# Attention's first pass: a shorter lead, shared slots in the projection stage, and the shift's chain in one step

### What does this kernel compute?

```python
qkv = layernorm(x) @ W_attn            # 16 query heads and 4 key heads of 16, 4 value heads of 64
q, k = rope(q), rope(k)
probs = softmax(q @ k.T / 4)           # 1024 x 1024 for each of 4 x 16 heads
x = x + concat(probs @ v) @ W_out + b_out
h = layernorm(x)
x = x + h @ W_base + b_base + (h @ A_s) @ B_s + top2_of_6_experts(h; A_r, B_r, W_router)
```

### Which lines change?

LEAD goes from 16 to 12, which is EARLY, so that no units and no double steps are needed between the projection stage and the loop. The first S2 (`scores(0)`) moves into the last round of the projection stage. In that stage an even unit takes the slot of the odd unit ahead of it, and the slots alternate by pairs; VectorE takes a maximum ahead of a tile's products. The shift's logarithm is taken at the end of step 3, and subtraction, both parts and the transpose stand at the head of step 4. Two fetches go behind the put of the second block's shift.

```diff
-LEAD = 16
+LEAD = 12
...
-            at_shift, at_split, at_turn = 0, 1, 2
+            at_shift, at_turn = 3, 4
...
             def unit(j):
-                return j // TPB, j % TPB // QUAD, j % QUAD, (bank_early if j < EARLY else bank_s1) + 2 * (j % 2)
+                bank = bank_early + 2 * ((j + 1) // 2 % 2) if j < EARLY else bank_s1 + 2 * (j % 2)
+                return j // TPB, j % TPB // QUAD, j % QUAD, bank
 
             def before(j):
-                return -1 if j in (EARLY, EARLY + 1) else j - 2
+                if j < EARLY:
+                    return j - 1 if j % 2 == 0 else j - 3
+                return j - 2 if j >= EARLY + 2 else -1
-            def asked(n):
-                first = EARLY + 2 + 2 * n
-                return (first, first + 1) if first < n + LEAD else (n + LEAD,) if n + LEAD < UNITS else ()
-            def settled(n):
-                return n - 1 if n < TPB else n
...
             @block.sync
                 fetch_q(sp, 3)
-                fetch_kv(sp, 2)
-                fetch_q(sp, 4)
...
                         put_shift(pb + 1)
+                    if pb == 0:
+                        fetch_kv(sp, 2)
+                        fetch_q(sp, 4)
...
             @block.gpsimd
+                    if kt == at_turn and pb + 1 < BLOCKS:
+                        new_shift(pb + 1)
+                        low_shift(pb + 1)
                     if kt > 0:
                         add_keys(n)
-                    if settled(n) % TPB == at_shift and pb + 1 < BLOCKS:
-                        new_shift(pb + 1)
-                    if settled(n) % TPB == at_split and pb + 1 < BLOCKS:
-                        low_shift(pb + 1)
...
             @block.vector
+                    if t - 1 in early_at:
+                        row_max(early_at.index(t - 1))
                     if t < TILES:
                         products(t)
...
-                    if t - 1 in early_at:
-                        row_max(early_at.index(t - 1))
...
-                for j in (EARLY, EARLY + 1):
-                    row_max(j)
                 for n in range(UNITS):
-                    for j in asked(n):
-                        row_max(j)
-                    if settled(n) % TPB == at_turn and pb + 1 < BLOCKS:
+                    if kt == at_turn and pb + 1 < BLOCKS:
                         turn_shift(pb + 1)
+                    if n + LEAD < UNITS:
+                        row_max(n + LEAD)
...
             @block.scalar
-                sum_exp(EARLY)
                 for n in range(UNITS):
+                    if kt == at_turn and pb + 1 < BLOCKS:
+                        high_shift(pb + 1)
                     probabilities(n)
-                    if settled(n) % TPB == at_shift and pb + 1 < BLOCKS:
-                        log_sum(pb + 1)
-                    if settled(n) % TPB == at_split and pb + 1 < BLOCKS:
-                        high_shift(pb + 1)
...
-                    if len(asked(n)) == 2:
-                        sum_exp(asked(n)[0])
-                    elif n + LEAD - 1 < UNITS and summed(n + LEAD - 1):
+                    if n + LEAD - 1 < UNITS and summed(n + LEAD - 1):
                         sum_exp(n + LEAD - 1)
+                    if kt == at_shift and pb + 1 < BLOCKS:
+                        log_sum(pb + 1)
...
             @block.tensor
+                    if t == TILES + 1:
+                        scores(0)
                     if t >= 2:
                         turn(t - 2)
...
-                for j in (EARLY, EARLY + 1):
-                    scores_max(j)
-                scores(0)
                 for n in range(UNITS):
-                    for j in asked(n):
-                        scores_max(j)
+                    if n + LEAD < UNITS:
+                        scores_max(n + LEAD)
```

### What did one profiled run look like?

How to read it: one execution, slowest core, us unless ns; L and a number is a source line. 1 busy time by engine, 2 the same in 40 slices (tenths; PEclk the granted TensorE clock), 3 DMA queues, 4 the chain that set the end, 5 groups by cost and what they waited for, 6 DMA issues and landing times. The chain is left out here.

```text
span 1208.7 us, 19576 instructions
## 1 busy us (share of the span) xinstructions
PE 1159.0 (96%) x5892; PEld 497.1 (41%) x5892; DVE 842.7 (70%) x1240; ACT 982.5 (81%) x2041; POOL 818.7 (68%) x844
## 2 busy tenths in 40 slices
PE   7877799999999999999999999999999999999897
PEld 6863223333333333333333333333333333333664
DVE  6787566777777777777777777777777777773586
ACT  4556788898989988999898888999889989898342
POOL 6863797677777777777776777777777777778320
PEclk9998999999999999999999999999999999999998
DMA  9934111111111111111111111111111111100011
GB/s 288 285 116 128 28 42 39 36 37 42 42 42 42 41 42 42 41 40 40 42 35 34 38 39 39 42 42 41 42 42 42 42 42 40 31 2 2 18 62 62
DMA packets 58361, 66.17 MB, mean 55 GB/s; under 512 B 25249, under 2 KB 35730, under 8 KB 58258
## 3 DMA queue, kind: packets, MB, share of 16 engines
q1 hardware_dynamic: 57566, 63.76, 18.8%
q10 hardware_dynamic: 692, 1.18, 0.3%
HBM read 49.17 MB, written 15.73 MB: 54 GB/s over the span
## 5 line engine op out<-in xcount | busy, mean ns | idle before, releaser
L689 DVE TENSOR_REDUCE negm<-ps 128x1 f32<-128x1024 f32 x512 | 626.1, 1223 | 283.5 <-PE ps L1055 283.5
L584 POOL TENSOR_TENSOR key_sums<-key_sums,probs 128x512 f32<-128x512 f32 x384 | 491.2, 1279 | 218.2 <-ACT probs L899 208.4
L899 ACT ACTIVATE probs<-ps 128x512 f32<-128x512 f32 x1024 | 559.0, 604 | 80.0 <-PE ps L1074 74.5
L1087 PE MATMUL ps<-probs,values 128*64 128x512 f32 x2048 | 552.2, 617 | 0.8 <-ACT probs L899 0.8
L845 ACT ACTIVATE ps<-ps,negm 128x1024 f32<-128x1024 f32 x256 | 279.7, 1093 | 3.9 <-DVE negm L689 3.9
L1055 PE MATMUL ps<-k,q 48*128 48x512 f32 x1024 | 257.5, 500 | 16.7 <-ACT ps L845 15.1
L1055 PEld LDWEIGHTS ps<-k,q 48*128 48x128 f32 x1024 | 96.0, 184 | 425.2 <-issue 247.0
L1074 PE MATMUL ps<-q,k 50*128 50x512 f32 x1024 | 209.3, 405 | 5.9 <-DMA q<-shift_rows 4.1
L1087 PEld LDWEIGHTS ps<-probs,values 128*64 128x64 f32 x2048 | 107.2, 135 | 160.2 <-ACT probs L899 94.4
L581 POOL TENSOR_TENSOR key_sums<-probs 128x512 f32<-128x512 f32 x64 | 81.7, 1277 | 65.5 <-ACT probs L899 55.6
L1111 PE MATMUL ps<-wo_h,late 128*128 128x256 f32 x512 | 122.8, 305 | 0.0
(11 more groups left out here) (89 smaller groups left out, 933.5 us busy)
## 6 DMA issues: line engine op xcount, KB each, us to landing
q<-qk_parts SPq DMA_DIRECT2D x384, 64.0 KB, 2.5
qk_parts<-late SPq DMA_DIRECT2D x16, 512.0 KB, 4.0
k<-qk_parts SPq DMA_DIRECT2D x62, 128.0 KB
q<-shift_rows SPq DMA_DIRECT2D x256, 2.0 KB
out_dram<-values SPq DMA_DIRECT2D x16, 256.0 KB, 2.1
k<-qk_parts SPq DMA_DIRECT2D x62, 64.0 KB
xs<-in_L_attn_x_dram SPq DMA_DIRECT2D x7, 512.0 KB, 6.6
probs<-in_x_dims_dram SPq DMA_DIRECT2D x5, 512.0 KB, 4.8
```

What stands on the lines that cost most here:

```text
L584: nc.gpsimd.tensor_tensor(total, total, new, ALU.add).then_inc(b_sum, 1)
L689: nc.vector.tensor_reduce(negm[:, pb % 4, j % TPB:j % TPB + 1], ps[:, bank:bank + 2, :], AX.XY, ALU.max, negate=True).then_inc(b_max, 1)
L899: nc.scalar.activation(probs[:, n % RING, h, :], ps[:, bank_scores(n, h), :], ACT.Exp).then_inc(b_exp2, 1)
L1087: mm = nc.tensor.matmul(ps[h * DV:(h + 1) * DV, bank_ctx, :], values[:, rows, g * DV:(g + 1) * DV], probs[:, n % RING, h, :], start=(kt == ...
```

### How fast was the old version?

| | |
|---|---|
| median of three runs | 1213.51 us |
| the profiled execution's own time | 1210.77 us |
| its span | 1208.7 us |
| TensorE busy | 1159.0 us, 96% |
| ScalarE busy | 982.5 us, 81% |
| VectorE busy | 842.7 us, 70% |
| GpSimd busy | 818.7 us, 68% |
| TensorE busy from 400 to 600 us | 200.00 of 200.00 us |
| granted clock from 100 to 110 us | 0.66 of full speed |

### Faster or slower?

New time over old: 1.0464, so slower.

The changed kernel takes 1268.89 us (median of four runs, 1268.08 to 1272.61) against 1213.32 us (four runs, 1213.0 to 1213.6). The ratio is 1.0464, 95% interval 1.0443 to 1.0486. It is slower by 55.6 us.

What follows compares the result with a forecast made beforehand. The prediction took TensorE to bound the steady part. Its terms, 53 + 8 + 1 - 5.5 - 3 - 4, summed to about +49 us, giving 1262 us, between 1240 and 1275.

Steps and rivals of the forecast that it cites:

- 0.9 us a block for the chain at the head of step 4, 53 us: Steady blocks: subtraction and copy delay step 4's exponentials, so TensorE stands about 0.9 us in each of 59 blocks, 53 us.
- The shorter lead as what makes it late: Shorter lead puts the next block's last maximum in step 3, ending at 516.67; exponentials start near 517.1, not 516.13.
- 2 us more in each of the four blocks in which GpSimd adds the bias, 8 us: First four blocks: GpSimd's 2.50 us bias precedes the subtraction, ScalarE already idles 1.37; about 2.0 us each, 8 in all.
- 1 us at the end for light steps lost: End of the kernel: twelve instead of sixteen light steps, 4 x (1.67 - 1.44), cost 1 us.
- 3 us from the early units' shared slots: Projection stage: the early units' shared slots give perhaps 3 us.
- 5.5 us from an earlier first context: Start: scores start once the shift's rows land at 102.67, first context was at 107.49; double steps go, about 5.5 us gained.
- 4 us from the two fetches behind the shift's put: Transfers moved behind the shift's remove most of a 4.12 us wait, 4 us gained.
- The other side, slack behind TensorE's modelled ends: Rival: ScalarE's wait for GpSimd falls into hidden TensorE slack, only the start counts, about 1203 us; chance of faster 0.06.

### Why was the prediction right, and where it missed?

The forecast was 1262 us, between 1240 and 1275, slower with a chance of 0.92; the time is 1268.9 us against 1213.3. The main cause is the one it named. A block has eight steps, 0 to 7; below, S1 is the first pass and the scores are the second. In the changed kernel ScalarE's copy of the shift stands ahead of step 4's exponentials and waits for GpSimd's subtraction, and TensorE, which is the bound, waits for the first of these exponentials to write the next scores. A block takes 16.59 us instead of 15.68, which makes 51.6 us over 55 blocks in the two traces; the medians are 55.6 us apart. With the copy alone moved behind the first exponential the kernel takes 1228.6 us, 40.3 us less (39.0 if each is taken against its own runs of the kernel before), and TensorE's wait for the exponentials falls from 52.1 to 1.5 us.

The steps of the forecast, one by one:

- **0.9 us a block for the chain at the head of step 4, 53 us.** Measured: 0.91 us more. Size and mechanism were right. The forecast had the last maximum, the subtraction and the copy set the start of the exponentials, 0.97 us later than before. Against the step's S1 matmul they start 0.95 us later (from 0.44 ahead to 0.51 behind), with the maximum's end at 503.87 and the subtraction at 503.95. The logarithm was left out of the forecast. It ends at 503.70, ahead of the maximum, so it does not set the time in the changed kernel. But it stands ahead of the same exponentials, and with the copy moved behind the first of them it holds TensorE up for the 0.21 us a block that stays. With the logarithm moved as well, the stretch from the S1 matmul to the block's key-sum matmul takes 1.58 us as before the change; it was 1.79 with the copy alone moved.
- **The shorter lead as what makes it late.** Only in part. With the lead left at sixteen and the chain put in step 4, the kernel takes 1261.7 us and blocks 16.34: 0.66 of the 0.91 us come from the place of the chain, whatever the lead, and 0.25 from the lead.
- **2 us more in each of the four blocks in which GpSimd adds the bias, 8 us.** Right, as far as it can be read. The intervals between key-sum matmuls that hold the waits of the third and fourth of these blocks are 19.48 and 19.66 us, and the two behind them, without bias, 17.52 and 17.07. In the kernel with only the fetches moved, where the clock does not fall there, they are 17.21, 17.25, 17.24 and 16.15. That is 5.9 us more in all; less 0.91 for each of the two blocks without bias, it is 4.1, or 2.0 for each with it, the fall of the clock included.
- **1 us at the end for light steps lost.** Too small: over the last three blocks the lag behind the kernel before grows from 55.0 to 60.5 us, where the forecast's terms make 1.9, this 1 us and one more chain of 0.9. The cause was not foreseen, and it can be read from the trace. In the last-but-one block GpSimd has the first set's reciprocal deviation in step 3, ahead of the subtraction, and so TensorE stands 2.01 us in the changed kernel:

```profile
1151.80 0.70 POOL L365 TENSOR_TENSOR rstd<-var_eps,neg_half 128x2 f32<-128x2 f32 x1
...
1153.01 0.20 POOL L555 TENSOR_TENSOR shift<-negm,lnden 128x8 f32<-128x8 f32 x1
...
1153.99 0.79 PE L1063 MATMUL ps<-q,k 50*128 50x512 f32 x2 [2.01 <-ACT probs L891]
```

  Around it, from 1140 to 1160 us, the granted clock is 0.85 of full speed, and the next interval, with light steps alone, takes 16.41 us where it was 14.70. What the clock alone costs here was not tried.
- **3 us from the early units' shared slots.** This term was mis-sized: alone they make the kernel 6.2 us faster (1205.8 against 1212.05), as S1's wait for ScalarE's sums falls from 15.1 to 5.3 us. In the changed kernel the last tile's products start at 91.68 instead of 98.34.
- **5.5 us from an earlier first context.** This step failed. The forecast took the end of the read's row, 102.67, for the landing of the first shift's rows, and the 4.8 us from there to the first context at 107.49 for room, with the slots' gain on top, 8.5 together. But that row is the issuing alone. The read's packets run to 103.53, and from the last of them to the first context it takes 3.96 us before and 3.88 after. The first context came 5.96 us earlier in all, no more than the read did (94.10 against 100.00). And the read was held: TensorE now stands 4.17 us for these rows. Their put was issued at 90.75, 7.75 us earlier than before, but the read came 3.35 us behind it, where it was 1.50. The put's packets start only at 92.90, 2.15 us behind its issue (in a steady block 0.83), and stores issued until 89.76 still have packets up to 93.46. With the slots' part alone in the kernel before it is 3.28 us, so the slots' earlier timing brings the delay; that it is the stores is argued from the times and was not tried. By block 1 the changed kernel was 3.0 us ahead, where the forecast's terms make 8.5: 5.5 + 3 + 4 for the start, the slots and the fetches, less 2.0 for each of two early blocks.
- **4 us from the two fetches behind the shift's put.** Right: alone they are worth 3.6 us, and the second block's wait for its rows goes from 4.1 to 0.2 us.
- **The other side, slack behind TensorE's modelled ends.** There was little to find: TensorE was busy for 200.00 of 200.00 us, and while the exponentials start 0.95 us later against the S1 matmul, the scores start 0.81 us later and the block takes 0.91 us more.

So the slots and the fetches are worth 9.8 us if taken alone (6.2 and 3.6; by the intervals 4.0 to 8.0 and 1.3 to 4.4). If these gains add up in the changed kernel, which was not tried, the rest of the change, the chain and the short lead, costs some 65 us (55.6 + 9.8).

The Trainium skill, page "TensorE: Matmul & The Clock Gate", section "Architectural detail: the array is 16× 32×32, not 1× 128×128", says that ScalarE and VectorE take their queues strictly in order. By that rule an exponential whose scores are ready stands as long as the copy ahead of it does, and the trace agrees: step 4's scores were written by 502.84, ScalarE was free from 503.70, and the exponentials started at 504.29, right behind the copy at 504.18.

### What carries over to other kernels?

On an engine that feeds the bound one, a short operation that waits for another engine belongs behind the work that the bound engine needs next: the copy lasts 0.20 us, and ahead of the exponentials it cost 0.70 us in each of some 60 blocks. When a chain across engines is pulled together in one step, read off for each engine what stands behind its link and how early that is needed. And check the other end as well. The later chain left the transfer of the shift's rows little room: with the logarithm moved behind the first exponential and the copy behind the second, step 4 was as short as before the change, and yet the kernel took 1229.5 us against 1228.6 with the copy alone moved, as TensorE now waited for the rows in step 7 (14.6 us in all, 7.4 with the copy alone moved).

### What did the runs show of the hardware that was not expected?

- A put of the 128 x 32 shift to DRAM and the read behind it take 1.50 us from issue to issue in most blocks, but 3.35 us at the start, with stores still on the way, and now and then in the steady part about as long (421.35 to 424.49 in one block of the changed kernel). Before the change this was hidden, as the scores come 8.08 us behind the put in the median steady block. With the chain in step 4 it is 6.4 us, with the short lead and with the lead of sixteen, and a long one shows as a wait. The Trainium skill, page "Perfetto Trace Analysis", section "DMA Instruction — HWDGE (DVE, Sync)", says that the increment of a semaphore comes only after the written data is confirmed, and that this can take surprisingly long for writes to HBM. The trace has 0.44 us for it here: the put is issued at 505.00, its packets run from 505.83 to 506.06, and the read behind it is issued at 506.50. The larger part of the 1.50 us, 0.83, lies ahead of the first packet. The long ones are late in the packets: at the start they end at 93.54, 2.79 us behind the issue, and at 421.35 at 423.49, 2.14 us behind it.
- Waits of about 3 us on TensorE cost more than their length. After the one that ends at 112.93 the context takes 1.97 us instead of 1.08, the granted clock from 113 to 119 us is 0.50 of full speed, and from 100 to 120 us it is 0.68, where it was 0.83 before the change. The steady waits of 0.65 us did not do that: the clock was granted in full from 400 to 600 us. The Trainium skill, page "TensorE: Matmul & The Clock Gate", section "What's actually happening", gives two levels, 1.2 and 2.4 GHz; 1.97 against 1.08 us fits a matmul at the lower one.
